# Where eight left-over keys stand among the tiles of an attention group

## What was changed

The eight-key tile becomes the sixth step (t = 5) of each group instead of the thirteenth; the last full tile closes the group. TILE_ORDER maps steps to tiles. The list LOW_ON_DVE always gives the eight-key step to VectorE, so steps 18, 31 and 44 go to VectorE, and 12 and 25 go back to GpSimd; 5, 38 and 51 are on VectorE either way. The flag that closes the accumulation moves to the last full tile.

```diff
--- before.py
+++ after.py
@@ -67,10 +67,13 @@
 STEPS = KV * NT
 LAG, P_RING, S_BANKS = 3, 5, 3
 
+REST_AT = 5
+TILE_ORDER = list(range(REST_AT)) + [NT - 1] + list(range(REST_AT, NT - 1))
+
 REST, REST_LOW, REST_AGAIN = KEY_TILES[-1][1], 32, 64
 
 
-LOW_ON_DVE = [g % NT == NT - 1 or (g % 3 == 2 if g < STEPS - NT else g % 2 == 1 or g >= STEPS - 3) for g in range(STEPS)]
+LOW_ON_DVE = [g % NT == REST_AT or (g % 3 == 2 if g < STEPS - NT else g % 2 == 1 or g >= STEPS - 3) for g in range(STEPS)]
 SIDE = {}
 PACKS = KVD // 128
 MAX_AT, NEGATE_AT = 10, 9
@@ -392,8 +395,8 @@
 
         def probabilities(g):
 
-            n, slot = KEY_TILES[g % NT][1], g % P_RING
-            low = p_hi[REST_AGAIN:REST_AGAIN + n, slot, :] if g % NT == NT - 1 else p_lo[0:n, slot, :]
+            n, slot = KEY_TILES[TILE_ORDER[g % NT]][1], g % P_RING
+            low = p_hi[REST_AGAIN:REST_AGAIN + n, slot, :] if g % NT == REST_AT else p_lo[0:n, slot, :]
             return p[0:n, slot, :], p_hi[0:n, slot, :], low
 
         def q_homes(kv):
@@ -612,12 +615,12 @@
                     act.wait_ge(exp_done, g + 1)
                     if g >= P_RING:
                         act.wait_ge(weighed, g - P_RING + 1)
-                    if g % NT == NT - 1:
+                    if g % NT == REST_AT:
                         nc.scalar.activation(p_hi[REST_LOW:REST_LOW + REST, g % P_RING, :], of, ACT.Copy)
                     nc.scalar.activation(high, of, ACT.Copy).then_inc(p_hi_ready, 1)
 
                 for g in range(STEPS):
-                    kv, t, n = g // NT, g % NT, KEY_TILES[g % NT][1]
+                    kv, t, n = g // NT, g % NT, KEY_TILES[TILE_ORDER[g % NT]][1]
                     for use in SIDE.get(g - 1, []):
                         take(use)
                     act.wait_ge(scored, g + 1)
@@ -848,7 +851,7 @@
 
                 def score(g):
                     kv, t = g // NT, g % NT
-                    k0, n = KEY_TILES[t]
+                    k0, n = KEY_TILES[TILE_ORDER[t]]
                     if g < S_BANKS:
 
                         wait_proj_bank(pe, LAST_USES[g] + NPB)
@@ -867,21 +870,22 @@
 
                 def weigh(g):
                     kv, t = g // NT, g % NT
-                    n, slot = KEY_TILES[t][1], g % P_RING
+                    tile, slot = TILE_ORDER[t], g % P_RING
+                    n = KEY_TILES[tile][1]
                     out = ps[0:HD + 1, o_bank(kv), 0:GT]
                     pe.wait_ge(p_hi_ready, g + 1)
                     if g == 0:
                         pe.wait_ge(kv_lo, done_before(PROJ_USES, len(PROJ_USES), "KV"))
                     if t == 0 and kv >= 2:
                         pe.wait_ge(o_copied, kv - 1)
-                    if t == NT - 1:
+                    if tile == NT - 1:
                         pe.wait_ge(*low_done(g))
-                        pe.matmul(out, v_hi[:, t, kv, :], p_hi[:, slot, :], start=False, stop=True).then_inc(weighed, 1)
+                        pe.matmul(out, v_hi[:, tile, kv, :], p_hi[:, slot, :], start=False, stop=False).then_inc(weighed, 1)
                         return
-                    pe.matmul(out, v_hi[0:n, t, kv, :], p_hi[0:n, slot, :], start=t == 0, stop=False)
-                    pe.matmul(out, v_lo[0:n, t, kv, :], p_hi[0:n, slot, :], start=False, stop=False)
+                    pe.matmul(out, v_hi[0:n, tile, kv, :], p_hi[0:n, slot, :], start=t == 0, stop=False)
+                    pe.matmul(out, v_lo[0:n, tile, kv, :], p_hi[0:n, slot, :], start=False, stop=False)
                     pe.wait_ge(*low_done(g))
-                    pe.matmul(out, v_hi[0:n, t, kv, :], p_lo[0:n, slot, :], start=False, stop=False).then_inc(weighed, 1)
+                    pe.matmul(out, v_hi[0:n, tile, kv, :], p_lo[0:n, slot, :], start=False, stop=t == NT - 1).then_inc(weighed, 1)
 
                 pe.wait_ge(ident_ready, 2)
                 s.keep_clock(pe, Y_BANK, WARM_START)
```

## The program it belongs to

```python
B, Q, D = (8, 64, 512)          # shapes given by the inputs: x is 8x100x512
H, KV, HD = (16, 4, 96)
hidden = jnp.concatenate([context, latents], axis=1)      # 1544 keys
q = (latents @ Wq.T).reshape(b, q_len, H, HD)
k = (hidden @ Wk.T).reshape(b, s_len, KV, HD)
v = (hidden @ Wv.T).reshape(b, s_len, KV, HD)
...
scores = jnp.einsum('bkgqd,bksd->bkgqs', q, k) * scale
attn = jax.nn.softmax(scores.astype(jnp.float32), axis=-1).astype(q.dtype)
out = jnp.einsum('bkgqs,bksd->bkgqd', attn, v)
```

## The kernel as it stood

| | before |
|---|---|
| time, median of three | 276.04 us |
| the profiled execution, its own time | 276.17 us |
| span of that profile (slowest core) | 274.3 us |
| TensorE matmul busy | 247.2 us, 90% |
| VectorE / ScalarE / GpSimd busy | 167.2 / 154.0 / 124.4 us |
| first exp of the attention, and the last copy-out L577 | starts at 76.9 us, starts at 151.50 us |

### Its profile

One profiled execution on the slowest core, in us unless ns is written; L12 is line 12 of the kernel. 1 busy time (PEld: TensorE's weight loads), 2 busy tenths in 40 slices (PEclk: granted clock), 3 DMA queues, 4 the chain that ended last, 5 costly groups with the idle time before them and its releaser, 6 DMA issues. The chain is left out here.

```text
span 274.3 us, 3825 instructions; the slowest of 8 cores (272.8 to 274.3 us)
## 1 busy us (share of the span) xinstructions
PE 247.2 (90%) x1310; PEld 207.5 (76%) x1310; DVE 167.2 (61%) x493; ACT 154.0 (56%) x312; POOL 124.4 (45%) x74
## 2 busy tenths in 40 slices
PE   6799999999999999999999847498099999999995
PEld 6698999997889888888897533498044687866795
DVE  2577425624869685794443478888888864474221
ACT  4587745263277775875988538255664235474120
POOL 8254583456037343643443007758789300156500
PEclk9999999999999999999999975555579999999999
DMA  6995312007500000000000049897872206700001
GB/s 145 290 315 173 116 43 93 0 0 257 204 0 2 0 0 0 4 0 0 2 0 1 4 149 311 288 345 222 291 222 81 88 0 179 235 0 2 0 0 30
DMA packets 9834, 28.06 MB, mean 102 GB/s; under 512 B 1448, under 2 KB 4080, under 8 KB 9432
## 3 DMA queue, kind: packets, MB, share of 16 engines
q1 hardware_dynamic: 9816, 27.83, 32.0%
HBM read 27.62 MB, written 0.20 MB: 101 GB/s over the span
## 5 line engine op out<-in xcount | busy, mean ns | idle before, releaser
L503 POOL TENSOR_TENSOR a_early<-a_p,a_early 128x400 fp32r<-128x400 f32 x29 | 33.4, 1152 | 48.3 <-ACT a_early L617 48.1
L690 DVE TENSOR_REDUCE a_maxima<-ps 100x1 f32<-100x384 f32 (+1 forms) x64 | 34.4, 555 | 10.4 <-PE ps L829 9.3
L1134 POOL TENSOR_TENSOR t_halves<-t_raw,t_halves 128x1024 fp32r<-128x1024 f32 (+2 forms) x9 | 22.8, 2551 | 29.8 <-ACT t_halves L1160 24.5
L626 ACT ACTIVATE a_p<-ps 128x400 f32<-128x400 f32 (+1 forms) x52 | 26.0, 501 | 14.6 <-PE ps L142 13.9
L617 ACT ACTIVATE a_early<-a_p 128x400 fp32r<-128x400 f32 (+1 forms) x52 | 27.6, 530 | 0.0
L829 PE MATMUL ps<-a_k_hi,a_q_hi 96*100 96x384 f32 (+1 forms) x64 | 22.4, 352 | 0.9 <-DVE a_maxima L690 0.8
L1464 PE MATMUL ps<-t_raw 128*128 128x512 f32 x32 | 15.9, 662 | 7.6 <-DVE t_factors_u L1293 7.6
L674 DVE TENSOR_TENSOR a_k_lo<-ps,a_k_hi 96x384 fp32r<-96x384 f32 (+3 forms) x24 | 13.4, 558 | 13.3 <-ACT a_k_hi L548 13.1
L484 POOL TENSOR_TENSOR a_wq_lo<-a_raw,a_wq_hi 128x1536 fp32r<-128x1536 f32 x4 | 14.0, 3502 | 15.4 <-ACT a_wq_hi L583 15.4
L711 DVE TENSOR_TENSOR a_early<-a_p,a_early 128x400 fp32r<-128x400 f32 (+1 forms) x23 | 13.2, 575 | 12.4 <-ACT a_early L617 12.2
L140 PE MATMUL ps<-a_wkv_hi,a_early 128*128 128x384 f32 (+2 forms) x58 | 20.2, 349 | 0.0
(11 more groups left out here) (302 smaller groups left out, 668.8 us busy)
## 6 DMA issues: line engine op xcount, KB each, us to landing
a_raw<-in_wqT SPq DMA_DIRECT2D x4, 768.0 KB, 7.2
a_raw<-in_woT SPq DMA_DIRECT2D x1, 3072.0 KB, 12.6
t_rows<-in_ctx SPq DMA_DIRECT2D x5, 512.0 KB, 7.2
t_raw<-in_ctxT SPq DMA_DIRECT2D x3, 722.0 KB, 8.1
t_raw<-in_wgT SPq DMA_DIRECT2D x3, 688.0 KB, 5.1
a_raw<-in_ctxT SPq DMA_DIRECT2D x8, 192.0 KB, 8.2
t_raw<-in_wdT SPq DMA_DIRECT2D x1, 1536.0 KB, 9.1
t_rows<-in_wuT SPq DMA_DIRECT2D x2, 688.0 KB, 6.6
```

The costliest lines, as they stand in the source:

```text
L503: nc.gpsimd.tensor_tensor(low, of, high.bitcast(F32), ALU.subtract).then_inc(p_lo_ready, 1)
L626: nc.scalar.activation(p[0:n, g % P_RING, :], ps[0:n, SCORE_BANKS[g % S_BANKS], 0:GT], ACT.Exp, scale=scale).then_inc(exp_done, 1)
L690: nc.vector.tensor_reduce(maxima[:, i * G + g, c:c + 1], ps[0:T, turn_bank(use), 0:CHUNKS[c][1]], AX.X, ALU.max).then_inc(rough_max, 1)
L1134: nc.gpsimd.tensor_tensor(low, of, high.bitcast(F32), ALU.subtract).then_inc(piece_lo, 1)
```

## On the chip

The kernel needs nearly the same time, 0.19% more.

The changed kernel takes 276.41 us (median of 20 runs) against 276.14 us for the kernel before, run beside it: 0.27 us more by the medians, and the ratio of undisturbed runs is 1.0019 (95% interval 1.0010 to 1.0028). It is slightly slower. The ratio goes by means and makes 0.52 us (0.28 to 0.77), more than the medians do, because 5 of the 20 changed runs took 277.3 to 277.7 us, with one core 0.9 to 1.7 us longer than any other.

The account below looks back on a forecast made before the run. The prediction took TensorE's issue of matmuls to bound the kernel where the change acts. Its terms, 0.55 + 0.36 + 0.3 - 0.3, about 0.9 us saved, gave 275.15 us; it predicted 275.2 us, range 274.6 to 275.9 us.

Parts of the forecast that it names:

- The end of the attention: In the closing chain, a full tile last takes ScalarE's second copy off ahead of the remainder: about 0.55 us less.
- The last score two matmuls earlier: The short weighing step now lies ahead of the last score, which comes 0.36 us earlier if TensorE keeps the pace.
- Waits behind the ends of the earlier groups gone: TensorE's waits after the double copy, 0.17 us, and 0.39 us for its weight load, mostly go: some 0.3 us saved.
- New waits of 0.3 us: Double copy meets ScalarE's pack; remainders of steps 18, 31, 44 stand behind VectorE's pack: 0.3 us lost, most in last group.
- TensorE sets the pace: Where the change acts, TensorE's matmul issue sets the pace: six matmuls take 1.09 us, about 0.18 us each.
- The strongest way to the other side: ScalarE never recovers the extra copy in the last group; stalls behind packs reach 0.5 us in three groups: about 276.6 us.

## Looking back

### Why the prediction was wrong

The kernel took 276.41 us against 276.14 us for the one before (ratio 1.0019, 1.0010 to 1.0028); the prediction was 275.2 us, between 274.6 and 275.9 us, and faster. (A step scores one tile of keys and weighs an earlier one; the remainder is the low part of a tile's probabilities; the pack is the copying of the previous group's finished output, first by ScalarE and then, for its own remainder, by VectorE; the double copy is ScalarE's two copies of the eight-key tile's high part.) The main cause of the measured outcome is a wait that the move itself made (the waits are told as the distance between two scores less 0.18 us for each matmul between them): in the last group TensorE lost 0.93 us before the one weighing matmul of the eight-key step. Its remainder stood behind the pack of the previous group's output in VectorE's list, and that pack was late through ScalarE's double copy. With the two swapped on VectorE in every group that has a pack, and nothing else changed, the wait fell to 0.13 us, the last score came 1.00 us sooner than in the changed kernel, and the kernel took 0.9966 (0.9953 to 0.9980) of the time before. With the second copy left out and VectorE's order kept, the wait fell to 0.24 us: it needs both, the late pack and the remainder behind it.

- **The end of the attention: right.** The prediction took the second copy off the closing chain for 0.55 us less. From the last score to the copy-out it was 3.59 us and is 2.98 us, 0.61 us less. ScalarE's last copy comes 0.68 us sooner behind the last score, and the two further matmuls fit into the idle time but for 0.07 us at most.
- **The last score two matmuls earlier, 0.36 us: right as a mechanism, lost in this kernel.** It needs TensorE to keep the pace, and it did not: the last score came 0.66 us later. With the remainder taken first it came 0.34 us earlier than before.
- **Waits behind the ends of the earlier groups gone, 0.3 us: right for VectorE and too small, wrong for GpSimd.** Two more matmuls stand behind each end now, 0.36 us. The steps across the first two ends took no longer for it (the stretches that hold them, 10 to 21 and 22 to 34, became 0.06 and 0.02 us shorter), and the step across the third went from 0.90 to 1.10 us. So about 1.0 us of waits for VectorE went or were filled, which paid for nearly all of these six matmuls. The wait for GpSimd stayed, 0.38 us after 0.39: it was for the remainder of a full tile, on which GpSimd had started 0.33 us before the second copy began, so the prediction had taken the wrong cause for it.
- **New waits of 0.3 us: this is the step that failed.** They came to about 2.0 us. They were named in the right place, behind the pack, and sized at a third of what the last group alone lost, as one number for all groups, without the copy, the pack and the remainder being laid out in time. The last group alone lost 0.93 us. In the second and third group the wait was 0.38 and 0.33 us (3.37 and 3.32 us between two scores, against 2.99 us when the second copy was left out), which cancelled the two matmuls saved in each. In the first group, which has no pack, some 0.4 us was lost: 0.31 us was won at one step and 0.36 us given back at the next, where TensorE waited for VectorE's rough maxima. The prediction had no term for that one.
- **TensorE sets the pace: true only of stretches.** A step of the last group takes 1.09 us of pure matmul issue, but the steps around the eight-key tile are set by the chain of copies, pack and remainder, and in the first group VectorE, working without a break, sets the pace.
- **Not foreseen: 0.23 us on VectorE.** The new list gives VectorE one instruction more. The last multiplication of the attention then starts 0.45 us after the reciprocal ahead of it, where it was 0.22 us. One instruction more at the start of the old kernel brought the same 0.45 us (ratio 1.0016, 1.0001 to 1.0031), one fewer in the changed kernel took it away (ratio 0.9999, 0.9990 to 1.0008).

The sum: the last score 0.66 us later, the end 0.61 us shorter, VectorE 0.23 us longer, 0.28 us more in all, beside 0.27 us by the medians and 0.52 us (0.28 to 0.77) by the ratio; what makes the ratio larger, a few longer runs of single cores, is not explained. In the prediction's own terms the sum is 0.61 + 0.36 + 1.0 - 2.0 - 0.23, about 0.3 us slower, where it had 0.9 us faster. With the eight-key tile moved in the last group alone, the scores of the first three groups kept their times within 0.07 us and the sum was 0.26 us: the net loss lies in the last group and in the one instruction. The strongest way to the other side, named at 276.6 us with 0.5 us of stalls behind each pack, came near the time that was measured. The outcome lies at the slow edge of what had a chance of 0.27, within 0.2%; slower than that had 0.05. But this rival is not what happened: it blamed ScalarE's load to the end of the group, and the waits were local, at one or two steps of each group, 0.38 and 0.33 us in the middle groups and 0.93 us in the last, and a change of order on VectorE was enough against the largest.

### What to carry to other kernels

When a step is moved, list what stands in front of its pieces in each engine's own order at the new place, and what those things wait for: ready work behind an instruction that waits for a third engine costs more than its own duration. A shorter step gives its time back unless the next wait is later too, so follow the gain from step to step, by the distance between like instructions, rather than add it to the sum. A wait behind the place that is changed need not come from it: look whether the awaited work had started before. A change in the number of an engine's instructions moved 0.23 us at an unrelated place here, so test small differences against a version with one instruction more or fewer.

### What the runs showed of the hardware

A single instruction at the start of VectorE's program decided whether two instructions some 150 us later stood 0.22 or 0.45 us apart, on eight cores of eight: added in the old order of tiles it brought the 0.45 us, taken out in the new order it brought the 0.22 us. In the kernel before with that instruction added, only two more distances between neighbouring VectorE instructions changed by over 0.06 us (median of the cores) from 15 us to the end, the two that follow from this one. That the place in the instruction list matters is shown; that it has to do with the loading of code is an assumption. The Trainium skill, "Runtime: NRT & Kernel Launch", section "Instruction fetch mechanics", says that an engine's instructions are fetched by DMA in blocks while it runs, and that crossing a block costs one bump of the DMA queue's tail, "mostly hidden". If this is such a crossing, it was not hidden here: 0.23 us, at a place where VectorE had just begun to work again after 1.77 us of waiting. The traces fit this without showing it: in each of the eight kernels and on all cores an 8 KB packet of instructions starts 1.09 to 1.45 us behind that reciprocal, whether the multiplication comes late or not, but the record does not name the engine that it is for. No run here shows where the blocks end.
